# The order of weight preparation, statistics and the first output pieces in a fused GroupNorm, quantised 3x3 convolution and residual kernel

### Which function is being tuned?

```python
# x: (32, 128, 56, 56) f32; w: (128, 128, 3, 3)
def _gn(v, G=32, eps=1e-05):                 # mean and variance over 4 channels x 56 x 56
    ...
    return ((g - m) / jnp.sqrt(s + eps)).reshape(v.shape)

def _L0_conv_ref(x, w, gamma, beta, mean, var):
    fact = gamma * jax.lax.rsqrt(var + EPS)
    ws = w * fact[:, None, None, None]
    delta = jnp.max(jnp.abs(ws), axis=(1, 2, 3), keepdims=True) / QMAX
    wq = _quant_ste(ws, delta)               # round to 8 bits
    y = conv 3x3, stride 1, padding 1 (x, wq)
    bias = beta - mean * fact
    ...
    y = y + bias_q[None, :, None, None]
    return jnp.where(y >= 0, y, SLOPE * y)

x = x + _L0_conv_ref(_gn(x), ...)
```

### What was edited?

ScalarE copies the third block of form weights and makes the end forms before it sums image 1, and takes the centres of image 1 after it has summed image 2. TensorE makes all three blocks of form weights before the first piece, and runs the second piece of image 0 before the mean of image 1. The identity matmuls ahead of the pivot's group average go from 36 to 56, those behind it from 12 to 6. VectorE takes the rest of image 1's top rows two operations sooner.

```diff
             filters(0)
             filters(1)
+            filters(2)
+            end_filters()
             sums(1)
             affine(0, 0)
-            centres(1)
             edge_head(0, BOTTOM)
             form_head(0, 2)
             sums(2)
+            centres(1)
             affine(0, 1)
             form_head(0, 1)
             squares(1)
-            filters(2)
             form_head(0, 0)
             centres(2)
             variance(1)
             affine(0, 2)
-            end_filters()
             group_shift(1)
...
             add_direct(0, 3)
+            subtract_head(dve, 1, TOP)
             form_two(1)
             forms_ends(1)
-            subtract_head(dve, 1, TOP)
...
-            warm(36)
+            warm(56)
             pe.wait_ge(average_ok, 3)
             pe.wait_ge(part_ok, 1)
             group_average(ps[:, 7, 3:4], partial[:, 0:1], pivot_done)
-            warm(12)
+            warm(6)
...
             form_weights(0)
             form_weights(1)
+            form_weights(2)
             direct(0, 0)
+            direct(0, 1)
             mean(1)
-            direct(0, 1)
-            form_weights(2)
             direct(0, 2)
```

### What did one profiled run look like?

The page is one execution under the profiler, slowest core; times in us unless marked ns, Lnnn a source line. Parts: engine busy times, 40 slices in busy tenths (PEclk is TensorE's granted clock), DMA queues, the critical chain, the costliest instruction groups (busy, mean ns, idle before and its releaser), DMA issues.

```text
span 98.6 us, 1998 instructions; the slowest of 8 cores (97.3 to 98.6 us)
## 1 busy us (share of the span) xinstructions
PE 84.8 (86%) x554; PEld 53.2 (54%) x554; DVE 84.0 (85%) x153; ACT 70.9 (72%) x93; POOL 20.7 (21%) x33
## 2 busy tenths in 40 slices
PE   0039299769999979999999999999999999999960
PEld 0039298336555635555655655555565555555860
DVE  3347995898999999999997799999899999995730
ACT  2364650699999999999957999997339999207430
POOL 5986194000000320006062006000020000700000
PEclk9999957999999999999999999999999999999998
DMA  1989999999304003000040000302900006930466
GB/s 10 254 194 313 312 301 305 329 363 341 136 0 163 0 0 160 9 0 3 0 163 0 0 7 15 148 3 114 374 0 7 7 0 252 407 155 0 169 275 214
DMA packets 3467, 13.57 MB, mean 138 GB/s; under 512 B 384, under 2 KB 1024, under 8 KB 3072
## 3 DMA queue, kind: packets, MB, share of 16 engines
q1 hardware_dynamic: 3456, 13.44, 39.8%
HBM read 7.01 MB, written 6.42 MB: 136 GB/s over the span
## 4 chain that ended last, share of the span: by engine, by line
PE 71%; DMA 15%; ACT 5%; SPq 3%; issue 2%; DVE 0%; ACTq 0%; DVEq 0%
PE ps L1068 47%; PE ps L1097 23%; DMA xt<-in_x 15%; ACT unused L425 3%; SPq L337 2%; PE ps L979 1%; ACT ps L491 1%; ACT wF L544 1%; SPq L333 1%; PE ps L993 1%; DVE xt L805 0%; ACT small L431 0%; ACT gvar L446 0%; ACT centre L433 0%; ACT centre L432 0%
## 5 line engine op out<-in xcount | busy, mean ns | idle before, releaser
L1068 PE MATMUL ps<-head,wT 128*128 128x392 f16 (+2 forms) x153 | 45.2, 321 | 0.7 <-DVE head L663 0.6
L1068 PE MATMUL ps<-rest,wT 128*128 128x392 f16 (+2 forms) x153 | 45.1, 321 | 0.0
L1097 PE MATMUL ps<-fhead,wF 128*128 128x392 f16 x72 | 23.8, 331 | 0.8 <-ACT wF L544 0.7
L1097 PE MATMUL ps<-frest,wF 128*128 128x392 f16 x72 | 23.8, 331 | 0.0
L1068 PEld LDWEIGHTS ps<-head,wT 128*128 128x128 f16 x153 | 14.9, 98 | 10.8 <-issue 1.8
L1068 PEld LDWEIGHTS ps<-rest,wT 128*128 128x128 f16 x153 | 14.9, 97 | 9.3
L491 ACT ACTIVATE ps<-ps,ybias,yscale 128x392 f32<-128x392 f32 (+2 forms) x17 | 10.6, 626 | 10.0 <-PE ps L1068 9.8
L984 PE MATMUL ps<-ident 128*128 128x128 f16 x70 | 6.8, 281 | 6.5 <-ACT ws L512 6.5
L732 DVE SCALAR_TENSOR_TENSOR frest<-form,scale,fhead 128x784 f16<-128x784 f32 x12 | 12.2, 1025 | 0.0
L483 ACT ACTIVATE fhead<-form,scale 128x784 f16<-128x784 f32 x12 | 11.2, 943 | 1.2 <-POOL scale L403 1.2
L403 POOL TENSOR_TENSOR scale<-gvar,power 128x1 f32<-128x1 f32 x4 | 4.7, 1170 | 32.9 <-ACT gvar L446 31.6
(11 more groups left out here) (101 smaller groups left out, 104.0 us busy)
## 6 DMA issues: line engine op xcount, KB each, us to landing
xt<-in_x SPq DMA_DIRECT2D x3, 1568.0 KB, 17.7
out<-xt SPq DMA_DIRECT2D x4, 784.0 KB, 3.4
out<-xt SPq DMA_DIRECT2D x7, 392.0 KB, 2.4
xt<-in_x SPq DMA_DIRECT2D x3, 392.0 KB, 7.6
xt<-in_x SPq DMA_DIRECT2D x2, 196.0 KB, 7.2
packed<-in_weights SPq DMA_DIRECT2D x1, 290.0 KB, 3.0
packed<-in_weights SPq DMA_DIRECT2D x1, 288.0 KB, 5.0
out<-xt SPq DMA_DIRECT2D x1, 196.0 KB, 3.5
```

The source lines that it names most:

```text
L1068: ins = pe.matmul(piece_psum(i, k), wT[:, tap, :], part[:, b, at + dy:at + dy + hi - lo, dx:dx + W], start=(n == 0), stop=(n == len(order) ...
L1097: ins = pe.matmul(to, wF[:, dx, slot, :], part[:, i % RING, slot_rows(slot), dx:dx + W], start=(dx == 0 and part is fhead), stop=(dx == 2 ...
```

### How long did it take before?

| what | value |
|---|---|
| time, median of 3 runs | 101.46 us (100.8 to 111.1) |
| profiled execution's own time | 100.15 us |
| span of the slowest core in it | 98.6 us (cores 97.3 to 98.6) |
| TensorE matmul, busy | 84.8 us (86%) |
| VectorE, busy | 84.0 us (85%) |
| ScalarE, busy | 70.9 us (72%) |
| chain that ended last | TensorE 71%, DMA 15%, ScalarE 5% |

### What did the forecast say?

The prediction took TensorE, all but continuously busy from the first piece, to bound the kernel. It summed -0.7 us on cores like core 1, -0.7 + 0.9 = +0.2 us on cores like core 3: 101.2 us, range 100.1 to 102.1.

### Faster or slower?

Change in run time: +1.5%.

The kernel after the change took 102.67 us (median of 4 runs, 102.35 to 103.05), the kernel before 101.29 us in the same comparison (100.8 at its fastest). The ratio is 1.0154, with a 95% interval of 1.0089 to 1.022. The forecast was 101.2 us, in a range of 100.1 to 102.1.

A forecast was written before the change was run, and what follows sets the result against it.

The forecast's parts named there:

- Piece (1, 0) starts about 0.7 us sooner; that is the gain: Image 1's first direct piece on TensorE: with its input subtracted sooner, it starts about 0.7 us sooner, lowering the time.
- The change takes away all three waits of TensorE, 2.2 us at most: TensorE, core 1: waits for sums (0.83 us), weight block (0.65), end filters (0.73) all go; not all 2.2 us arrives.
- Twenty more identity matmuls delay the pivot on most cores, by about 0.9 us: Kernel front, cores like core 3: average, pivot, first piece about 0.9 us later; core 1's wait absorbs it.
- The path to the other side: Kernel front, late cores: extra identity matmuls at the slower rate, 1.4 us delay, VectorE gives none back; 102.2 us.

### Why was the prediction wrong?

**The main cause.** VectorE's queue sets the pace from the first piece to the forms of image 1 (the matmuls of its middle rows), and the change put idle time into it. The forms of image 1 wait for the last share of image 0, the last of the VectorE operations that combine image 0's forms into output rows. From the start of the first piece to the start of that share the kernel needed 26.95 us in the mean over the cores before and 28.17 us after, and image 1's forms start 0.8 us behind the share in both. With the new identity matmuls put back to their old number, the rest of the change still cost 1.04% (0.37% to 1.71%) of the 1.54%, with that stretch at 28.12 us or more on every core. An added VectorE operation of 0.76 us, whose result nobody uses, lengthened the stretch by 0.7 us on a core whose first piece had not moved and made TensorE wait 0.73 us there.

The parts add up. On the cores that agree with each other, at least four of the eight in each kernel, the stretch was 26.84 us before, 27.64 us with VectorE's subtraction moved alone, 27.3 us with the order on TensorE and ScalarE changed alone, and 28.15 us with both. The mean span of all cores says the same: 0.7 us more for the subtraction alone, 0.5 us for the order alone, 1.2 to 1.3 us for both, 0.6 us for the identity matmuls alone and 1.8 us for the whole change.

**"Piece (1, 0) starts about 0.7 us sooner; that is the gain": this step failed.** The prediction held that TensorE sets the pace and entered the earlier start of image 1's first directly computed piece as 0.7 us off the time; the stretch that was to get shorter got 1.2 us longer. With the whole change the piece started 21.33 to 21.36 us after the first piece on seven cores, instead of 21.39 to 21.75 us; with the subtraction moved alone it started 20.89 to 20.96 us after it on four cores. Neither helped: behind it stand the forms of image 1, and they wait for the last share. In the kernel before, core 6, TensorE and VectorE:

```profile
44.64 0.33 PE L1068 MATMUL ps<-rest,wT 128*128 128x392 f16 x1
45.02 0.33 PE L1097 MATMUL ps<-fhead,wF 128*128 128x392 f16 x1
```
```profile
44.21 0.55 DVE L769 TENSOR_TENSOR ends<-ps,plus 128x392 f32<-128x392 f32 x1
```

The piece and its neighbour ended at about 44.97 us, the forms started at 45.02 us, and the last share had started 0.81 us ahead of them. The two engines arrived almost level, and the share was the later one: matmuls in a piece start 0.17 us apart, the forms came 0.38 us after the last of them, and on all eight cores they started 0.80 or 0.81 us after the share. The profile shows no wait there, and the chain that ended last showed only TensorE. After the change TensorE waited 1.41 us at this place. What the prediction counted as harmless, that the subtraction could start only when xn, its input from ScalarE, is there, was the cost: VectorE idled 0.70 us in front of it. With this move alone the kernel was 0.77% slower (0.31% to 1.23%).

**"The change takes away all three waits of TensorE, 2.2 us at most": they went, and nothing was gained.** With the new order of weight forms, filters and sums alone the kernel was 0.64% slower (0.24% to 1.05%). TensorE stood ready for the third piece, the fourth piece and image 1's first piece ahead of their inputs, and waited 0.86, 0.89 and 1.01 us for VectorE there. The copies ahead of the sums made ScalarE finish piece 0 later, and VectorE waited 0.37 us for that. The waits were also read from one core. The one for the sums stood on four of eight only (cores 0, 1, 3 and 6, 0.36 to 0.83 us). On the other four TensorE already waited for VectorE in the kernel before; core 4:

```profile
28.15 0.33 PE L1068 MATMUL ps<-head,wT 128*128 128x392 f16 x1 [0.51 <-DVE xt L805]
38.80 0.33 PE L1068 MATMUL ps<-head,wT 128*128 128x392 f16 x1 [0.29 <-DVE rest L312]
```

**"Twenty more identity matmuls delay the pivot on most cores, by about 0.9 us": right in kind and in size, for the whole change.** The pivot came 0.77 us later in the mean and the first piece 0.82 us. Alone, the identity matmuls moved the first piece by 0.53 us and the time by 0.36%, an interval that reaches from none to 0.78%. That the cores that were latest would absorb them held on two cores (pivot at 12.13 and 12.37 us before, 12.04 and 12.23 us after), but another took their place: the latest first piece came at 18.35 us before and at 19.14 us after. There the identity matmuls ran at 105 ns each, not at the 61 ns taken from core 3.

**The path to the other side came near the measured 102.67 us by other steps.** It was 102.2 us, with the identity matmuls at the slow rate delaying the front by 1.4 us; that adds up if the 0.7 us gain of the piece is kept (101.5 - 0.7 + 1.4). Measured were 0.8 us at the front and 1.2 us more behind it: one term too large, the other of the wrong sign. That its sum is only 0.5 us off is in part luck.

The Trainium skill states in "DVE: scalar operands, raw-bit mode, write accounting and state across instructions", section 5 ("Flops that outlive an instruction"), that VectorE's queue is one in-order queue. The trace agrees: behind the 0.70 us wait for xn, the next operation, `form_two(1)`, which needs nothing from xn, started at 40.25 us on core 6, after the subtraction.

### What carries over to other kernels?

When two engines arrive level at a join, the chain that ended last names one of them. Read the waits on all cores and not only on the slowest: here half of the cores did not have the largest of those to be removed. Before a wait is removed, read the busiest other engine's timeline back from the join, and count every gap that the change opens in its queue. An operation moved up in an in-order queue is worth its place only if its input is there at the new place; otherwise the wait is paid by everything behind it. And filler work in front of a short, needed matmul should end before that matmul's input is ready on the quickest core, and not on the slowest.

### What did the runs show of the hardware that was not expected?

**Filler matmuls ran at two rates under the same recorded clock.** Core 6 of the kernel after, TensorE:

```profile
6.86 6.03 PE L984 MATMUL ps<-ident 128*128 128x128 f16 x56 [6.86 <-ACT ws L512]
12.73 0.33 PE L979 MATMUL ps<-partial,average 128*128 128x1 f32 x2
12.92 0.50 PE L984 MATMUL ps<-ident 128*128 128x128 f16 x6
13.25 0.71 PE L1007 MATMUL ps<-ident,wq 128*128 128x128 f16 x9
```

The 56 identity matmuls ahead of the group average took 5.87 us from their start to that of the next row, 105 ns each; the six behind it took 0.33 us, 55 ns each. Between 7 and 15 us the record of the granted clock says 1.00 throughout (columns: stretch, its length, busy time of TensorE, its weight loads, VectorE, ScalarE and GpSimd with counts of what is running in it, granted clock, DMA share, GB/s):

```profile
11.00:12.00 1.00, 1.00 (x12) 1.00 (x11) 0.10 (x1) 0.14 (x1) 0.47 (x1) 1.00 1.08 336
...
13.80:15.00 1.20, 1.20 (x25) 1.20 (x23) 1.20 (x4) 1.20 (x3) 1.20 (x1) 1.00 0.98 324
```

The rates are those of the two levels, 1.2 and 2.4 GHz: the Trainium skill, "TensorE: Matmul & The Clock Gate", section "Wait — 56ns, not 53.3ns?", has 106.7 ns from start to start at the lower and 55.6 ns at the higher for 128 columns, and the two stretches agree. In the kernel before, core 1 ran identity matmuls from 13 to 14 us at a recorded 0.50, with the same count in a microsecond as core 6 above from 11 to 12 us at a recorded 1.00:

```profile
13.00:14.00 1.00, 1.00 (x12) 1.00 (x11) 1.00 (x3) 0.75 (x2) 1.00 (x1) 0.50 0.91 263
```

So in these first microseconds the recorded clock alone does not tell the rate; the time of a known matmul does.

**Some cores fell to half clock in the middle of the weight matmuls, after TensorE had idled for 1.65 to 2.02 us.** With the order of weight forms changed alone, core 7 idled 2.02 us ahead of image 0's group average:

```profile
15.17 0.35 PE L979 MATMUL ps<-spread,average 128*128 128x3 f32 x2 [2.02 <-DVE spread L643]
15.40 3.46 PE L993 MATMUL ps<-combine,wq 128*128 128x512 f16 x9
18.66 2.07 PE L1068 MATMUL ps<-head,wT 128*128 128x392 f16 x9
```
```profile
15.00:16.00 1.00, 0.83 (x5) 0.71 (x6) 0.51 (x4) 0.00 (x0) 0.00 (x0) 1.00 0.93 251
16.00:17.00 1.00, 1.00 (x5) 0.37 (x4) 0.54 (x3) 0.60 (x1) 0.55 (x1) 0.52 1.00 301
17.00:18.00 1.00, 1.00 (x4) 0.44 (x3) 0.90 (x3) 0.32 (x2) 0.00 (x0) 0.50 0.83 284
```

The granted clock was 0.50 to 0.52 of full from 16 to 18 us, that is 1.2 GHz, and the nine weight matmuls took 3.46 us instead of 2.13 us on core 6 of the kernel after. With all three blocks ahead of the first piece, this delays it: the piece started 4.96 us after the aggregate of image 0's statistics, against 3.80 us on most cores, and that core had the longest span of the run, 100.3 us. Core 5 of the kernel after did the same (3.16 us for the nine, 1.65 us of idle time before), and so did seven more cores in the other profiled executions, after 1.75 to 1.96 us. Other cores with idle times as long kept the full clock: core 1 of the kernel after with 1.74 us, and core 7 with 1.98 us where the added operation stood behind the shares. In the kernel before, core 1, the one from which the prediction read its waits, fell earlier, behind an idle time of 1.74 us ahead of the pivot's group average. So the runs show that it happens on a core now and then, and not when. It weighs on the time, which is that of the slowest core: with the identity matmuls changed alone, the three cores that fell needed 27.6 us from the first piece to the last share, and the five others 26.84 us.
